# Batch 1's block-diagonal keys in a decoder layer: copied by transfers, or multiplied out by two engines

## The chip, the cores and the metric

One Trainium2 chip, all 8 cores. The batch of 32 is split into 8 times 4, and each core runs the same program on its own four batch entries (batch 0 to 3 below), without any exchange between the cores. The metric is the device time in microseconds of the slowest core; lower is better. A core has TensorE (matmuls and transposes, into PSUM), VectorE, ScalarE, GpSimd and SyncE, which here only issues DMA transfers. In rows of the profile they are PE (PEld for its weight loads), DVE, ACT, POOL and SP.

## What is computed

One decoder layer: self-attention with a learned choice of 64 keys per row, cross-attention to a context of 120 rows, and a mixture of 8 experts, each behind a layer norm and added to the residual. The change is in the cross-attention:

```python
q = split_heads(layernorm(x) @ wq_k + wq_b, 16)       # 16 heads of 16 columns, 256 rows
k = split_heads(ctx @ wk_k + wk_b, 16)                # 120 context rows
v = split_heads(ctx @ wv_k + wv_b, 16)
logits = einsum('bhqd,bhkd->bhqk', q, k) / 4 + (1 - mask) * -1e9
attn = softmax(logits) * group_prob[:, None]
x = x + einsum('bhqk,bhkd->bhqd', attn, v) (heads joined) @ wo_k + wo_b
```

## The kernel before

**Stages in a written order.** The program has two blocks. The first (self_attention) runs the self-attention of the four batches and the first part of batch 0's cross-attention. The second (cross_and_feed) runs the rest of the cross-attention and the experts of all four. In each block the work is cut into stages with names such as c_p.1.2.0: a kind, the batch, and indices. One long list, CROSS_ORDER (L1171) for the second block, gives their order. Each engine walks this list from front to end and executes, for each stage, the instructions that it has in it, in that order; so each engine has one queue that is strictly in order, and an instruction that waits on a semaphore holds up all that stands behind it on its engine. Stages of several engines are linked by semaphores. PSUM banks are filled and drained in turn: the class Fills (L97) makes TensorE wait until a bank's former content was drained.

**Precision.** Matmuls run on pairs of rounded values: a value's high half "h" is a rounded copy, its low half "l" the remainder, and a product is three matmuls (hh, hl, lh). So a tile that feeds TensorE is made by a copy on one engine and a subtraction on another.

**The logits.** The 16 heads have only 16 columns each, so four heads are handled by one matmul: keys are laid out block-diagonally. The tile kbd has, for each half (h, l) and each of two groups c of 128 rows (8 heads of 16 columns), four blocks of 120 context rows; in block j only the rows of the heads with number j modulo 4 hold keys, all others are zero. A stage c_l.k.c.t multiplies 128 query rows with these blocks (64 partitions by 480 columns at a time, six matmuls, L1947) into two PSUM banks of 480 logits each.

**How kbd is filled.** Batch 0's kbd is made in the first block by key_blocks (L277, L280): two multiplies of the keys, repeated four times along the columns, with a 0/1 pattern that marks each block's own rows (in the tile cst at K_BD); VectorE does c=0 and GpSimd c=1. They write zeros too. For batches 1 to 3, GpSimd makes the rounded keys kr in the stage c_kb.k.c (key_halves, L1311: a copy, L1317, a wait on its own semaphore, and a subtraction, L1318), and then SyncE, in the same stage, issues eight transfers (L1370), one for each head's 16 rows, that copy the keys of both halves into the head's block; the zeros between stay. TensorE waits in c_l for all of a group's transfers (blocks_ready, L1308).

**The order around the change.** This is the part of the list in which it lies:

```python
c_p.0.2.0 c_xb.0 c_kv.1 c_p.0.2.1 c_v.0 c_re.0.0 c_kb.1.0 c_p.0.3.0 c_re.0.1 c_r.0.1 w_down.0.0 c_kb.1.1
c_rb.0.0 c_p.0.3.1 c_ns.2.1 c_ol.0.0 c_o.0.0 c_rb.0.1 c_o.0.1 c_ng.1 c_oh.0.0 c_ol.0.1 c_w.0 c_oh.0.1 c_ns.2.2
w_down.0.1 c_n2.0.0 w_down.0.2 c_s.1.0.0 ... c_l.1.0.0
```

What the stages are, with the lines that the rows name:

- c_kv.1 (L1715 to L1730): VectorE adds the bias to batch 1's keys and values (kf, vf) and signals GpSimd.
- c_p.0.i.t: TensorE transposes batch 0's softmax weights (L1959), VectorE multiplies them by the group probabilities (L1769).
- c_r.0.f: VectorE's reciprocal of the softmax sums (L1762); c_re.0.f: GpSimd spreads it over the heads' columns (L1431) once it is there; c_rb.0.f: TensorE transposes that (L1966).
- c_o.0.f: TensorE's weights times values (L1982), once all c_p of its heads were multiplied; c_ol.0.f: VectorE scales the result (L1782); c_oh.0.f: its halves, by ScalarE (L1541) and then GpSimd (L1437).
- w_down.0.n: the halves of the experts' last weights, by ScalarE (L1482) and GpSimd (L1403).
- c_w.0: TensorE's output projection of batch 0 (twelve matmuls, L1895), once both c_oh.0.f are done; drained by VectorE.
- c_l.1.f.t, c_s.1.i.t, c_e.1.i.t: batch 1's logits on TensorE (L1947), their mask and row minimum on VectorE (L1751), the exponentials on ScalarE (L1522). TensorE's c_l.1.0.0 comes directly behind c_w.0 in its own queue.

Of the kernel before, what the change touches and what calls it, by code (L numbers as in the profile page):

```python
# [7 lines left out]
F = mybir.dt.float32  # L8
R = mybir.dt.float32r
I32 = mybir.dt.int32  # L10
ALU = mybir.AluOpType
# [5 lines left out]
P = 128  # L17
T = L // P
# [32 lines left out]
LC = 120  # L51
HX, DX = 16, 16
HPT = P // DX
HC = 4
# [27 lines left out]
K_BD = K_ESB + E  # L82
# [128 lines left out]
def self_attention(nc, keep, both, x, w1, k1, rope, ident, w2, ctxt, gp, mask, k2, batches=B):  # L211
# [958 lines left out]

CROSS_ORDER = ordered("""  # L1171
    c_ns.2.0 c_e.0.2.0 c_e.0.2.1 c_p.0.0.0 c_e.0.3.0 c_p.0.0.1 c_p.0.1.0 c_e.0.3.1 c_r.0.0 c_ct.1 c_p.0.1.1
    c_p.0.2.0 c_xb.0 c_kv.1 c_p.0.2.1 c_v.0 c_re.0.0 c_kb.1.0 c_p.0.3.0 c_re.0.1 c_r.0.1 w_down.0.0 c_kb.1.1
    c_rb.0.0 c_p.0.3.1 c_ns.2.1 c_ol.0.0 c_o.0.0 c_rb.0.1 c_o.0.1 c_ng.1 c_oh.0.0 c_ol.0.1 c_w.0 c_oh.0.1 c_ns.2.2
    w_down.0.1 c_n2.0.0 w_down.0.2 c_s.1.0.0 c_n2.0.1 c_ns.2.3 c_n2.0.2 c_s.1.0.1 c_n2.0.3 c_s.1.1.0 c_n2.0.4
    c_l.1.0.0 c_s.1.1.1 c_n2.0.5 c_e.1.0.0 c_e.1.0.1 c_n2.0.6 c_n2.0.7 c_e.1.1.0 c_n2.0.8 c_v.1 c_n2.0.9 c_e.1.1.1
# [43 lines left out]
def cross_and_feed(nc, keep, both, ctxt, gp, mask, out, w2, batches=B):  # L1220
# [6 lines left out]
    with ExitStack() as ctx:  # L1227
# [78 lines left out]


        def blocks_ready(eng, k, c):  # L1308
            eng.wait_ge(kbd_in[c], 16 * HPT * k)

        def key_halves(eng, unit, link, k, c):  # L1311

            eng.wait_ge(kf_ready, k + 1)
            if k > 1:

                eng.wait_ge(kbd_in[c], 16 * HPT * (k - 1))
            link(unit.tensor_copy(kr["h"][:, c, :], kf[:, c, :]))  # L1317
            unit.tensor_tensor(kr["l"][:, c, :], kf[:, c, :], kr["h"][:, c, :].bitcast(F), ALU.subtract)\  # L1318
                .then_inc(kr_done[c], 1)
# [3 lines left out]
        @block.sync  # L1323
        def _(sp):
            def rows(t, k):
                return t[k].rearrange("(t p) c -> p t c", p=P)

            def fetch_context(k):
                sp.dma_start(cin, ctxt[k].rearrange("(c p) l -> p c l", p=P)).then_inc(ctx_in, 16)

            def fetch_mask(k):
                sp.dma_start(mi[:, :, :], rows(mask, k)).then_inc(mi_in, 16)

            def store(k, parts=1):
                n = T // parts
                for t in range(T):

                    ff.wait_drained(sp, ("f_dn", k, t))
                    if t % n == n - 1:
                        here = slice(t + 1 - n, t + 1)  # L1340
                        sp.dma_start(rows(out, k)[:, here, :], ob[:, here, :]).then_inc(stored, 16)


            for s in stages:
                kind, k, a = s[0], s[1], s[2:]
                if kind == "c_ct":
                    if k + 1 < batches:

                        sp.wait_ge(both.ctt_ready, k + 1)
                        fetch_context(k + 1)  # L1350
                elif kind == "c_ng":
                    if k + 1 < batches:

                        sp.wait_ge(neg_ready, k + 1)
                        fetch_mask(k + 1)
                elif kind == "c_p":
                    if a == (NIT // T - 1, T - 1) and k + 1 < batches:

                        fc.wait_drained(sp, s)
                        sp.dma_start(gpt[0:LC, :], gp[k + 1]).then_inc(gp_in, 16)  # L1360
                elif kind == "c_kb":
                    if k:
                        c, = a

                        sp.wait_ge(kr_done[c], k)
                        if k > 1:
                            fc.wait_full(sp, ("l", k - 1, (c + 1) * HPT // HC - 1, T - 1))
                        for j in range(HPT):
                            own = slice(j * DX, (j + 1) * DX)
                            sp.dma_start(kbd_all[own, :, c, j % HC, :].bitcast(F), both.kr_all[own, :, c, :].bitcast(F)).then_inc(kbd_in[c], 16)  # L1370
                elif kind == "f_dn":
                    t, = a
                    if t == T - 1 and k + 1 < batches:
                        store(k)
            store(batches - 1, T)

            sp.wait_ge(stored, (batches - 1 + T) * 16)

        @block.gpsimd
        def _(pool):  # L1380
            own = [0]

            def link(ins):
                own[0] += 1
                ins.then_inc(s_own["pool"], 1)

                pool.wait_ge(s_own["pool"], own[0])

            nc.gpsimd.memset(vpad[:, :, :, :], 0.0).then_inc(zeroed, 1)

            pool.wait_ge(const_in, 16)

            pool.wait_ge(zeroed, 1)

            for s in stages:
                kind, k, a = s[0], s[1], s[2:]
                if kind == "w_down":


                    n, = a  # L1400
                    here = slice(n * DN_CH, (n + 1) * DN_CH)
                    pool.wait_ge(down_hi, n + 1)
                    nc.gpsimd.tensor_tensor(dn["l"][:, here], dn_raw[:, here], dn["h"][:, here].bitcast(F), ALU.subtract)\  # L1403
                        .then_inc(down_split, 1)
                elif kind == "c_norm":


                    pool.wait_ge(guess, NG * (k - 1))
                    for n in range(3):
                        link(nc.gpsimd.tensor_tensor(nt[:, :], rstd[:, :], rstd[:, :], ALU.mult))  # L1410
                        link(nc.gpsimd.tensor_tensor(nt[:, :], nt[:, :], var[:, :], ALU.mult))
                        link(nc.gpsimd.tensor_scalar(nt[:, :], nt[:, :], -0.5, 1.5, ALU.mult, ALU.add))
                        i = nc.gpsimd.tensor_tensor(rstd[:, :], rstd[:, :], nt[:, :], ALU.mult)
                        if n < 2:
                            link(i)
                        else:
                            i.then_inc(rstd_ready, 1)
                elif kind == "c_kb":

                    key_halves(pool, nc.gpsimd, link, k, *a)  # L1420
                elif kind == "c_ct" and k > 1:

                    pool.wait_ge(ctt_hi, k + 1)
                    nc.gpsimd.tensor_tensor(ctt["l"], cin, ctt["h"].bitcast(F), ALU.subtract).then_inc(both.ctt_ready, 1)
                elif kind == "c_re":
                    f, = a
                    pool.wait_ge(rsc_ready, k * CT + f + 1)
                    if k or f:
                        fc.wait_full(pool, ("c_rb",) + divmod(k * CT + f - 1, CT))

                    nc.gpsimd.tensor_copy(rs.rearrange("p t (h d) -> p t h d", d=DX),  # L1431
                                          rsc[:, :, :].unsqueeze(3).broadcast_to([P, T, HPT, DX])).then_inc(rs_ready, 1)
                elif kind == "c_oh":
                    f, = a

                    pool.wait_ge(ox_hi, k * CT + f + 1)
                    nc.gpsimd.tensor_tensor(ox["l"][:, f, :], of[:, f, :], ox["h"][:, f, :].bitcast(F), ALU.subtract)\  # L1437
                        .then_inc(ox_ready, 1)
                elif kind == "c_v":


                    pool.wait_ge(kf_ready, k + 1)
                    if k:

                        fc.wait_full(pool, ("c_o", k - 1, CT - 1))
                    for c in range(CT):
                        blocks = vpad[0:LC, c, :, :].rearrange("p (i j) (v d) -> p i (j v) d", j=2, d=DX)[:, :, 0:4:3, :]
                        ins = nc.gpsimd.tensor_copy(blocks, vf[0:LC, c * P:(c + 1) * P]
                                                    .rearrange("p (i j d) -> p i j d", j=2, d=DX))
                    ins.then_inc(v_ready, 1)  # L1450
                elif kind == "c_xb":

                    if k:

                        fc.wait_drained(pool, ("c_w", k - 1))
                    nc.gpsimd.tensor_tensor(xb[:, :, :], x1[:, k, :, :],
                                            cst[:, K_XOB:K_XOB + C].unsqueeze(1).broadcast_to([P, T, C]),
                                            ALU.add).then_inc(xb_ready, 1)
                elif kind == "f_hh":

                    e, = a

                    pool.wait_ge(hr_hi, k * E + e + 1)
                    nc.gpsimd.tensor_tensor(hr["l"][:, e, :], hf[:, e % 4, :], hr["h"][:, e, :].bitcast(F), ALU.subtract)\  # L1464
                        .then_inc(hr_ready, 1)
# [123 lines left out]
        def _(dve):  # L1589
# [97 lines left out]
            for s in stages:  # L1687
# [27 lines left out]
                elif kind == "c_kv":  # L1715
# [12 lines left out]
                                                       cst[0:LC, K_XVB:K_XVB + C], ALU.add), s)  # L1728
                    fc.wait_drained(dve, s)
                    dve.sem_inc(kf_ready, 1)  # L1730
                elif kind == "c_q":

                    f, = a
# [452 lines left out]
```

## Time and profile before

| what | us |
|---|---|
| median of 3 runs | 407.13 (406.19 to 407.66) |
| the profiled execution, its own time | 407.14 |
| its span, first to last instruction, slowest core (core 1) | 405.4 |
| spans of the other cores | 402.2 to 404.4; core 2 has 404.4 |

Busy share of the span on core 1: TensorE 91%, its weight loads 78%, VectorE 85%, ScalarE 66%, GpSimd 52%. The mean granted clock of TensorE is 0.97 of full speed. Times in rows are microseconds from the start of the span, on core 1 if nothing else is said. A busy engine is not by that a bound: what counts is which wait ends last at the place in question. The second block begins at about 250, and the part of the list printed above runs from there to about 280. In a row of the timeline, "x2" joins two instructions that follow each other, its time is that of both, and the bracket at the end gives the idle time in front of the row and what ended it.

### The profile page before, as it was taken

The numbers are of one execution on the slowest core, as the hardware profiler recorded it, in microseconds if no ns is written. First come the engines' busy times: TensorE is split into PE (matmuls) and PEld (weight loads), VectorE is DVE, ScalarE is ACT, GpSimd is POOL, SyncE is SP. The second block draws the span as 40 slices with busy tenths as digits, with TensorE's granted clock in tenths as the row PEclk, the third lists the DMA queues.
The fourth block names the chain that finished last, engine by engine and source line by source line (L and its number), as shares of the span: only waits on it lengthen the run. The fifth ranks groups of instructions, "written<-read, shape, count | busy, mean of one in ns | idle before, by whom it ended". The sixth has DMA issues, their size and how long they took to land. (4 is left out here: it accounts for less than half of the span.)

```text
span 405.4 us, 9965 instructions; the slowest of 8 cores (402.2 to 405.4 us)
## 1 busy us (share of the span) xinstructions
PE 368.5 (91%) x3040; PEld 316.9 (78%) x3040; DVE 343.8 (85%) x1429; ACT 266.7 (66%) x871; POOL 211.4 (52%) x354
## 2 busy tenths in 40 slices
PE   0758899999999999999999797869999999999896
PEld 0648888879888888887898567647988988899795
DVE  2599999898899989999999775768999999898592
ACT  2554599845898559885789886545757747665231
POOL 2277377873476825698685973434082228007022
PEclk9988999999999999999999999957999999999999
DMA  7950300020001100000200103020001001000000
GB/s 186 302 155 2 79 2 2 2 79 2 2 2 20 60 2 2 2 1 2 53 5 14 27 0 117 9 44 12 2 21 30 28 14 27 27 2 2 26 2 27
DMA packets 10400, 14.13 MB, mean 35 GB/s; under 512 B 5004, under 2 KB 7916, under 8 KB 10220
## 3 DMA queue, kind: packets, MB, share of 16 engines
q1 hardware_dynamic: 10348, 13.49, 12.4%
q8 instruction: 26, 0.43, 0.4%
q14 instruction: 26, 0.21, 0.2%
HBM read 11.70 MB, written 1.05 MB: 31 GB/s over the span
## 5 line engine op out<-in xcount | busy, mean ns | idle before, releaser
L458 POOL TENSOR_TENSOR s_sm<-s_sm,s_rinv 128x512 f32<-128x512 f32 x64 | 67.3, 1076 | 23.1 <-DVE s_rinv L912 23.1
L621 ACT ACTIVATE s_sm<-s_sm,s_nm 128x256 f32<-128x256 f32 x128 | 63.5, 505 | 4.9 <-DVE s_nm L903 4.7
L903 DVE CUSTOM_DVE_ANT_0 s_sm<-s_ps,s_mb 128x256 f32<-128x256 f32 x128 | 47.6, 418 | 5.7 <-PE s_ps L1123 3.3
L1522 ACT ACTIVATE w_raw<-w_raw,nmx 128x120 f32<-128x120 f32 x112 | 42.5, 383 | 8.1 <-DVE nmx L1751 7.0
L635 ACT ACTIVATE s_pt<-s_ps 128x512 f32<-128x512 f32 x64 | 36.9, 595 | 9.6 <-PE s_ps L1123 8.6
L1895 PE MATMUL x_ps<-x_x2th,wh 128*128 128x256 f32 (+1 forms) x136 | 39.8, 293 | 1.7 <-DVE x_x2tl L1630 1.7
L1895 PE MATMUL x_ps<-x_x2tl,wh 128*128 128x256 f32 (+1 forms) x136 | 38.4, 282 | 0.0
L1895 PE MATMUL x_ps<-x_x2th,wl 128*128 128x256 f32 (+1 forms) x136 | 38.3, 281 | 0.0
L1123 PE MATMUL s_ps<-idn,s_sm 128*128 128x128 f32 x256 | 37.7, 278 | 0.6 <-DVE s_nm L903 0.5
L1464 POOL TENSOR_TENSOR x_hrl<-x_hf,x_hrh 128x256 fp32r<-128x256 f32 x32 | 22.8, 738 | 25.8 <-ACT x_hrh L1578 25.5
L944 PE MATMUL s_ps<-s_pt,s_va 128*64 128x256 f32 x256 | 34.5, 391 | 1.8 <-DVE s_nm L903 1.1
L1123 PEld LDWEIGHTS s_ps<-idn,s_sm 128*128 128x128 f32 x256 | 28.4, 140 | 8.3 <-issue 4.7
L467 POOL TENSOR_TENSOR s_otl<-s_on,s_oth 128x256 fp32r<-128x256 f32 x32 | 23.4, 741 | 18.3 <-ACT s_oth L648 18.2
L944 PE MATMUL s_ps<-xnth,wh 128*128 128x256 f32 x96 | 29.8, 310 | 1.8 <-issue 1.7
L944 PE MATMUL s_ps<-wh,xnth 128*128 128x384 f32 (+1 forms) x80 | 29.2, 365 | 1.6 <-DVE xntl L733 1.5
L1895 PEld LDWEIGHTS x_ps<-x_x2th,wh 128*128 128x128 f32 (+1 forms) x136 | 24.8, 183 | 4.4 <-DVE x_x2tl L1630 2.7
L944 PE MATMUL s_ps<-xntl,wh 128*128 128x256 f32 x96 | 28.2, 294 | 0.0
L944 PE MATMUL s_ps<-xnth,wl 128*128 128x256 f32 x96 | 28.1, 293 | 0.0
L450 POOL TENSOR_TENSOR s_rs<-front_f,s_t 128x320 f32<-128x320 f32 x32 | 27.9, 871 | 0.0
L841 DVE MAX8 s_top<-front_f 128x8 f32<-128x256 f32 x64 | 26.2, 418 | 0.4
L944 PE MATMUL s_ps<-wl,xnth 128*128 128x384 f32 (+1 forms) x80 | 26.4, 330 | 0.0
L944 PE MATMUL s_ps<-wh,xntl 128*128 128x384 f32 (+1 forms) x80 | 26.3, 329 | 0.0
(234 smaller groups left out, 1270.3 us busy)
## 6 DMA issues: line engine op xcount, KB each, us to landing
w_raw<-in_w SPq DMA_DIRECT2D x8, 385.0 KB, 4.7
s_pt<-in_w SPq DMA_DIRECT2D x3, 512.0 KB, 8.8
s_g1t<-in_w SPq DMA_DIRECT2D x2, 512.0 KB, 10.4
s_sm<-in_w SPq DMA_DIRECT2D x2, 512.0 KB, 12.4
w_raw<-in_w SPq DMA_DIRECT2D x1, 1024.0 KB, 6.6
x<-in_x SPq DMA_DIRECT2D x1, 768.0 KB, 13.8
kbd<-front_r SPq DMA_DIRECT2D x48, 15.0 KB, 1.8
out_dram<-x_ob SPq DMA_DIRECT2D x3, 256.0 KB, 2.2
```

The lines of the kernel that those rows point to most:

```text
L450: nc.gpsimd.tensor_tensor(rs[:, g % 2, t, 0:ROT], t1[:, t, :], t2[:, t, :], ALU.add).then_inc(summed, 1)
L458: nc.gpsimd.tensor_tensor(two, two, rinv[:, u % DEEP, 2 * j:2 * j + 2].unsqueeze(2) .broadcast_to([P, 2, L]), ALU.mult).then_inc(pr_ready[ ...
L467: nc.gpsimd.tensor_tensor(to[1], on[:, u % 2, :, :], to[0].bitcast(F), ALU.subtract)\
L621: ins = nc.scalar.activation(sm[:, u % DEEP, h, :], sm[:, u % DEEP, h, :], ACT.Exp, bias=nm[:, u % DEEP, h:h + 1], scale=-1.0, accum_out=r ...
L635: fb.drained(nc.scalar.activation(pt[:, u % 2, :, j * 2 * P:(j + 1) * 2 * P], fb.bank(s)[:, :].rearrange("p (k n) -> p k n", k=T), ACT.Cop ...
L841: nc.vector.max(top8[:, t, :], score[:, t, :]).then_inc(topped[t], 1)
L903: ins = nc.vector.tensor_tensor_reduce(out=sm[:, u % DEEP, h, :], in0=fb.bank(s)[:, i * L:(i + 1) * L], in1=mb[:, t, :], scale=-SCALE, sca ...
L944: return nc.tensor.matmul(out, lhs, rhs, start=start, stop=stop)
L1123: ins = nc.tensor.transpose(fb.bank(s)[:, o:o + P], sm[:, u % DEEP, 2 * j + i, c * P:(c + 1) * P], idn[:, :])
L1464: nc.gpsimd.tensor_tensor(hr["l"][:, e, :], hf[:, e % 4, :], hr["h"][:, e, :].bitcast(F), ALU.subtract)\
L1522: ins = nc.scalar.activation(lm[:, t, h, :], lm[:, t, h, :], ACT.Exp, bias=nmx[:, t, h:h + 1], scale=-1.0, accum_out=sm[:, t, h:h + 1])
L1895: ins = nc.tensor.matmul(out, lhs(a, c), rhs(b, c), start=(n == 0), stop=(n == last))
```

## The change

Batch 1's kbd is made as batch 0's is, by two multiplies each on VectorE (c=0) and GpSimd (c=1), in two new stages c_kd.1.0 and c_kd.1.1 that follow c_kb.1.0 and c_kb.1.1 in the list. SyncE issues no transfers for batch 1. Waits that counted batch 1's transfers now count the multiplies: c_l.1, and GpSimd's c_kb.2, which overwrites kr. Batches 2 and 3 go on with transfers.

```diff
 CROSS_ORDER = ordered("""
     ...
-    c_p.0.2.0 c_xb.0 c_kv.1 c_p.0.2.1 c_v.0 c_re.0.0 c_kb.1.0 c_p.0.3.0 c_re.0.1 c_r.0.1 w_down.0.0 c_kb.1.1
+    c_p.0.2.0 c_xb.0 c_kv.1 c_p.0.2.1 c_v.0 c_re.0.0 c_kb.1.0 c_kd.1.0 c_p.0.3.0 c_re.0.1 c_r.0.1 w_down.0.0 c_kb.1.1 c_kd.1.1
...
         def blocks_ready(eng, k, c):
-            eng.wait_ge(kbd_in[c], 16 * HPT * k)
+            if k == 1:
+                eng.wait_ge(both.kbd_ready[c], 2)
+            else:
+                eng.wait_ge(kbd_in[c], 16 * HPT * (k - 1))
+
+        def key_blocks(unit, c):
+            for half in "hl":
+                ins = unit.tensor_tensor(
+                    kbd[half][:, c, :, :], kr[half][:, c, :].bitcast(F).unsqueeze(1).broadcast_to([P, HC, LC]),
+                    cst[:, K_BD:K_BD + HC].unsqueeze(2).broadcast_to([P, HC, LC]), ALU.mult)
+            ins.then_inc(both.kbd_ready[c], 1)

         def key_halves(eng, unit, link, k, c):
             eng.wait_ge(kf_ready, k + 1)
-            if k > 1:
-                eng.wait_ge(kbd_in[c], 16 * HPT * (k - 1))
+            if k == 2:
+                eng.wait_ge(both.kbd_ready[c], 2)
+            elif k > 2:
+                eng.wait_ge(kbd_in[c], 16 * HPT * (k - 2))
...
                 elif kind == "c_kb":                         # SyncE
-                    if k:
+                    if k > 1:
                         c, = a
                         sp.wait_ge(kr_done[c], k)
...
+                elif kind == "c_kd":                         # GpSimd
+                    c, = a
+                    if c % 2:
+                        pool.wait_ge(kr_done[c], k)
+                        key_blocks(nc.gpsimd, c)
...
+                elif kind == "c_kd":                         # VectorE
+                    c, = a
+                    if c % 2 == 0:
+                        dve.wait_ge(kr_done[c], k)
+                        key_blocks(nc.vector, c)
```

## Rows read from the trace of the kernel before

**Rows 1.** The page: the chain that ended last, shares by line.

```profile
PE x_ps L1895 13%; PE x_ps L2047 4%; PE x_ps L1959 3%; PE x_ps L1947 2%; PE x_ps L2033 1%; PE x_ps L1982 1%; POOL x_hrl L1464 1%; SPq L1370 1%; ACT w_raw L1522 1%; DVE w_raw L1751 1%; PE x_ps L1907 1%; DMA kbd<-front_r 1%; DVE x_gs L1841 1%; PE x_ps L1966 0%; DVE x_x2tl L1630 0%
```

**Rows 2.** The same chain in order of time, 259 to 269: start, us, what.

```profile
259.00 0.41 POOL front_r L1318
259.42 0.75 SPq L1370
...
264.58 2.39 DMA kbd<-front_r
267.01 1.58 PE x_ps L1947 x5
...
268.75 0.28 DVE w_raw L1751
```

**Rows 3.** Timeline of TensorE, 258 to 273: start, us, engine, line, instruction.

```profile
258.65 0.62 PE L1959 MATMUL x_ps<-idn,w_raw 128*120 128x128 f32 x4
...
261.05 1.07 PE L1982 MATMUL x_ps<-x_ptc,x_vpad 120*32 120x256 f32 x16
264.05 0.39 PE L1895 MATMUL x_ps<-wh,x_oxh 128*128 128x256 f32 x1 [1.93 <-POOL x_oxl L1437]
...
265.48 0.42 PE L1895 MATMUL x_ps<-wh,x_oxl 128*128 128x256 f32 x1
267.01 2.77 PE L1947 MATMUL x_ps<-kbd,front_r 64*128 64x480 f32 x12 [1.11 <-DMA kbd<-front_r]
271.36 1.11 PE L1959 MATMUL x_ps<-idn,w_raw 128*120 128x128 f32 x4 [1.58 <-ACT w_raw L1522]
```

**Rows 4.** Timeline of GpSimd, 260 to 264, and ScalarE's last stage c_oh of batch 0.

```profile
260.23 0.40 POOL L1431 COPY w_raw<-x_rsc 128x256 f32<-128x256 f32 x1 [0.84 <-DVE x_rsc L1762]
260.59 1.28 POOL L1403 TENSOR_TENSOR wl<-w_raw,wh 128x512 fp32r<-128x512 f32 x1
261.81 0.35 POOL L1317 CAST front_r<-front_f 128x120 fp32r<-128x120 f32 x1
262.23 0.40 POOL L1318 TENSOR_TENSOR front_r<-front_f,front_r 128x120 fp32r<-128x120 f32 x1
262.59 1.41 POOL L1437 TENSOR_TENSOR x_oxl<-x_x2n_norm,x_oxh 128x256 fp32r<-128x256 f32 x2
...
262.65 0.42 ACT L1541 ACTIVATE x_oxh<-x_x2n_norm 128x256 fp32r<-128x256 f32 x1 [0.80 <-DVE x_x2n_norm L1782]
```

**Rows 5.** Timeline of VectorE, 258 to 260.

```profile
258.72 1.29 DVE L1769 TENSOR_TENSOR x_ptc<-x_ps,k 120x512 f32<-120x512 f32 x2 [0.21 <-DVE front_f L1727]
259.93 0.24 DVE L1762 RECIPROCAL x_rsc<-sums 128x16 f32<-128x16 f32 x1
```

**Rows 6.** Timelines of VectorE and GpSimd: batch 0's multiplies and what follows.

```profile
228.34 1.22 DVE L280 TENSOR_TENSOR kbd<-front_r,front_f 128x480 fp32r<-128x480 f32 x2
229.49 0.41 DVE L926 SCALAR_TENSOR_TENSOR s_on<-s_g1t,s_ps 128x256 f32<-128x256 f32 x1
...
232.79 1.93 POOL L280 TENSOR_TENSOR kbd<-front_r,front_f 128x480 fp32r<-128x480 f32 x2
234.68 1.43 POOL L467 TENSOR_TENSOR s_otl<-s_on,s_oth 128x256 fp32r<-128x256 f32 x2
```

**Rows 7.** Busy us by stretch: PE, PEld, DVE, ACT, POOL, granted clock, DMA, GB/s.

```profile
264.00:266.00 2.00, 1.85 (x12) 1.55 (x12) 0.07 (x1) 0.10 (x1) 2.00 (x2) 0.85 0.12 30
...
276.00:278.00 2.00, 2.00 (x10) 1.59 (x10) 1.94 (x5) 0.74 (x2) 1.43 (x5) 0.50 0.01 1
278.00:280.00 2.00, 2.00 (x14) 0.91 (x14) 1.76 (x11) 0.29 (x2) 1.41 (x8) 0.74 0.26 61
280.00:290.00 10.00, 10.00 (x94) 8.92 (x91) 8.65 (x56) 7.61 (x33) 1.85 (x3) 1.00 0.01 2
...
330.00:340.00 10.00, 9.57 (x92) 7.30 (x91) 9.37 (x35) 4.43 (x14) 5.41 (x10) 1.00 0.07 18
```

**Rows 8.** Timeline of TensorE on core 2: the twelve matmuls of c_l.1.0.0 and c_l.1.0.1.

```profile
267.07 1.57 PE L1947 MATMUL x_ps<-kbd,front_r 64*128 64x480 f32 x12 [1.16 <-DMA kbd<-front_r]
```

More of the change, by code:

```diff
@@ L1361, in _ @@
                 elif kind == "c_kb":
-                    if k:
+                    if k > 1:
                         c, = a
                         sp.wait_ge(kr_done[c], k)
-                        if k > 1:
-                            fc.wait_full(sp, ("l", k - 1, (c + 1) * HPT // HC - 1, T - 1))
+                        fc.wait_full(sp, ("l", k - 1, (c + 1) * HPT // HC - 1, T - 1))
                         for j in range(HPT):
```

## The prediction, made before the change was run

> **What bounds the kernel now.** I read first the chain that ended last, grouped by line [rows 1]. Most of it is matmuls of TensorE (L1895, L2047, L1959), but two small entries belong to the keys' copies: the issue of transfers by SyncE (L1370, 1%) and the landing of one (DMA kbd<-front_r, 1%). The same chain in order of time [rows 2] shows that both are batch 1's: the halves of its keys for c=0 are done at 259.41, eight issues run from 259.42, the last lands at 266.97, and c_l.1.0.0, the first logits of batch 1, starts at 267.01. Its first softmax step on VectorE, c_s.1.0.0, follows at 268.75. Taken alone this says that 7.6 us hang on the transfers, and that is how the view misleads.
>
> So I went to each engine's own rows. TensorE [rows 3] was not idle until 267.01: in its order c_w.0 (the output projection of batch 0, twelve matmuls of L1895) stands ahead of c_l.1.0.0, starts at 264.05 and ends at 265.90. The transfer cost TensorE the 1.11 us from 265.90 to 267.01 and no more. And c_w.0 itself waited 1.93 us for GpSimd (L1437). Why GpSimd was late stands in [rows 4]: from 260.23 it goes without a gap through c_re.0.1 (L1431), w_down.0.0 (L1403), c_kb.1.1 (L1317, L1318), c_oh.0.0 and c_oh.0.1 (L1437), and ends at 264.00; ScalarE had the input of the last one ready at 263.07, so the queue of GpSimd is the last to end. The first of these, c_re.0.1, waited for VectorE's reciprocal c_r.0.1 (L1762) at 259.93, and that stands behind two multiplies of c_p.0.2.1 and c_p.0.3.0 which VectorE issues without a pause from 258.72 [rows 5]. So **the second path** is VectorE c_p.0.3.0, c_r.0.1, GpSimd c_re.0.1 to c_oh.0.1, TensorE c_w.0. It ends only 1.11 us ahead of the transfers.
>
> What comes after c_l.1.0.0 is tied to it: VectorE's c_s, ScalarE's exponentials, and TensorE's transposes that wait for ScalarE at 271.36 [rows 3]. Behind that TensorE has nothing spare: of the seven stretches of 10 us from 280 to 350 the first has it busy for 10.00 us and the least busy one, from 330, for 9.57 [rows 7]. A delay at c_s.1.0.0 is therefore expected at the end in full.
>
> **The change part by part.**
>
> *Transfers out.* SyncE loses 16 issues, of which only the eight of c=0 lay on the chain, and their landing. Worth: the 1.11 us of TensorE's wait [rows 3], as c_w.0 stands in front. The loads that stand behind them on SyncE's queue (group probabilities, a mask) start earlier; no wait in [rows 3 to 5] names them.
>
> *Two multiplies on VectorE (c_kd.1.0), put ahead of c_p.0.3.0.* They do the same as batch 0's (L280): 1.22 us for the pair, and the next instruction starts 229.49 - 228.34 = 1.15 us after the first [rows 6]. They must first wait for c_kb.1.0 of GpSimd, done at 259.41 [rows 2]; with 0.06 us allowed for the signal they start at 259.47. VectorE would have started c_p.0.3.0 at 259.32 (258.72 + 1.29, less one of 0.69) [rows 5]. After: 259.47 + 1.15 = 260.62. Behind the waiting instruction stand c_p.0.3.0, c_r.0.1 and c_p.0.3.1, so all move by **+1.30 us**, and GpSimd, which waits for c_r.0.1, moves with them.
>
> *Two multiplies on GpSimd (c_kd.1.1), put between c_kb.1.1 and c_oh.0.0.* The pair took 1.93 us in batch 0, and the next instruction started 234.68 - 232.79 = 1.89 us behind the first [rows 6]. It follows the second instruction of c_kb.1.1 (262.23 before, 0.40 long, 263.53 to 263.93 now), after 0.07 for GpSimd's own signal (as between the two instructions of c_kb.1.1, 262.16 to 262.23): 264.00 to 265.89. Before, c_oh.0.0 started 0.36 us behind that instruction's start; now 2.36. So **+2.00 us**. Nearest other row for a two-input operation of GpSimd: 1.28 us for 512 columns at L1403 [rows 4], 1.20 for 480, 2.4 for the pair. Ends 1.9 and 2.4; I take the row of the same instruction.
>
> By the Trainium skill (GPSIMD Engine Reference, 4.1 Engine selection) a two-input elementwise operation belongs on VectorE, as GpSimd takes about twice as long; that rule speaks against this half of the change. The rows here show 1.93 against 1.22, a factor of 1.6; at twice, the pair would be 2.44 and the sum 0.5 us higher.
>
> *Together.* c_oh.0.1 ends at 264.00 + 1.30 + 2.00 = 267.30, and c_w.0 starts at 267.35 instead of 264.05: +3.30 us. The keys of c=0 are complete at 260.7 and those of c=1 at 266.0 (needed only for c_l.1.1.0, which stands behind the transposes of 271.36), so nothing of theirs is waited for any more, and c_l.1.0.0 follows c_w.0 directly: 3.30 - 1.11 = **+2.19 us**.
>
> *The clock.* TensorE stands idle for 1.93 us ahead of c_w.0 now, and the granted clock falls from 1.00 to 0.50 (2.4 to 1.2 GHz) during c_w.0: 0.85 on average from 264 to 266, still 0.50 from 276 to 278, 0.74 from 278 to 280 and 1.00 from there on [rows 7]. With the change c_o.0.1 (L1982), which ends at 262.12 now [rows 3] and waits for c_p.0.3.1, ends about 263.4; the idle time ahead of c_w.0 grows from 1.93 to 3.9 us, so I expect c_w.0 at the lower level. Price: four transposes of the same kind took 0.62 us at the higher and 1.11 us at the lower level [rows 3], a factor of 1.8; c_w.0's 1.85 us, a few matmuls of which were already slow, would become about 2.8: **+1.0 us** (bounds 0, if the clock holds, and 1.5). c_l.1.0.0 ran at the lower level already, and its start just behind c_w.0 instead of from rest saves about 0.15.
>
> The Trainium skill states (TensorE: Matmul & The Clock Gate, Part 1) that the throttled level is the default and that activity releases it, which the fall behind the idle stretch agrees with; without the fall the sum would be 1.0 lower.
>
> *Sum.* +1.30 + 2.00 - 1.11 + 1.0 - 0.15 = **+3.05 us** at c_s.1.0.0, and the same at the end. The profiled execution took 407.14 us (span 405.4 on core 1, 1.7 around it), equal to the median of the runs, 407.13. Forecast: 407.14 + 3.05 = **410.2 us**. Without the clock's term: 409.2. The other cores show the same order of work; on core 2, where c_l.1.0.0 ran at the higher clock before (1.57 against 2.77 us for twelve matmuls [rows 8]), the delay would be larger, but it starts from a span 1.0 us shorter (404.4 against 405.4).
>
> **Rivals.**
>
> *A, faster: the inserted work is covered and only the wait for the transfer goes.* Its place is GpSimd between c_kb.1.1 and c_oh.0.0. If c_oh.0.1 ends less than 1.1 us later than now, c_l.1.0.0 starts earlier. Price: up to 1.11 us at c_l.1.0.0, and up to 0.6 more if the clock then holds through its first half (as on core 2), so 406.0 to 405.4. For it: the chain's 1% + 1%. Against it: GpSimd has no gap from 260.23 to 264.00 [rows 4], and both insertions lie ahead of c_oh.0.1 in its order. Chance 0.06.
>
> *B, no change: the delay comes, but the clock gives it back.* If TensorE has longer stretches without gaps (c_w.0 and c_l.1.0.0 now touch), the clock may return before the stretch that TensorE alone bounds, from 276 to 279 [rows 7], which runs at half speed now: 1.4 us back. With c_w.0 at full clock as well, +3.05 - 1.0 - 1.4 leaves about +0.6: 407.8. Against it: it must happen on the slowest of eight cores. Chance 0.10.
>
> *C, much slower: the clock stays low longer or GpSimd's pair is dearer.* The pair at 2.4 adds 0.5, c_w.0 at its upper bound 0.5, and 2 us more at the lower level behind 279 cost 1.0: 412.2. Chance 0.10.
>
> **How the numbers follow.** The forecast has 0.74, with its own range from +1.4 (c_w.0 and c_l.1.0.0 at the higher clock, less 1.0 and 0.6) to +4.1 (GpSimd's pair at 2.4 and c_w.0 at its upper bound, plus 0.5 and 0.5): 408.5 to 411.2. Taking in most of C and the upper edge of B the range becomes **408.2 to 411.8**, about 8 in 10. A difference under 0.3%, 1.2 us, cannot be told from none. Faster by more: most of A, 0.05. Within: B and the rest of A, 0.11. Slower: 0.84.
>
> **What would show it.** In the changed profile: no transfer kbd<-front_r before 290; a pair of multiplies of 1.2 us on VectorE near 259.5 and one of 1.9 us on GpSimd near 264; c_re.0.1 later by 1.3; c_oh.0.1 ending near 267.3; TensorE waiting for L1437 about 3.9 us, not for a transfer; c_l.1.0.0 close behind c_w.0; c_s.1.0.0 near 271.8; from 280 on the same rows, moved. I am wrong if c_w.0 starts before 265.5, if the multiplies run beside other work of GpSimd's queue, or if the gap between the two kernels shrinks after 280.

## The result and the profile after

The changed kernel took **411.02 us** (median of 4 runs, 409.91 to 411.25) against 407.39 for the kernel before in the same sessions: +3.63 us, ratio **1.0087**, 95% interval 1.0072 to 1.0103. The profiled execution took 411.25 us, with a span of 409.5 on its slowest core, now core 5. In the changed kernel the lines have moved: the multiplies are L1318 on both engines, key_halves L1332 and L1333, c_re L1450, w_down L1417, c_oh L1456, c_w.0 L1919, c_l L1971, c_s L1775. Core 5 stands some 0.06 us from where core 1 stood before (its halves for c=0 start at 259.06, against 259.00 in [rows 2]), so times can be set side by side.

The chain that ended last, in order of time, core 5 (start, us, what):

```profile
260.06 0.65 DVE kbd L1318
260.72 0.60 DVE x_ptc L1793
261.31 0.17 DVE x_rsc L1786
...
261.54 0.40 POOL w_raw L1450
261.94 1.24 POOL wl L1417
...
264.01 1.93 POOL kbd L1318 x2
265.94 0.33 POOL x_oxl L1456
...
267.36 2.94 PE x_ps L1919 x12
```

What to see: where [rows 2] had SyncE's issues and a landing transfer, the chain now runs through both pairs of multiplies, the whole of GpSimd's queue and c_w.0. What the prediction called the second path is the first.

The timelines of VectorE, GpSimd and TensorE on core 5, which answer to [rows 3 to 6]:

```profile
259.49 1.23 DVE L1318 TENSOR_TENSOR kbd<-front_r,front_f 128x480 fp32r<-128x480 f32 x2
260.63 0.68 DVE L1793 TENSOR_TENSOR x_ptc<-x_ps,k 120x512 f32<-120x512 f32 x1
...
261.54 0.40 POOL L1450 COPY w_raw<-x_rsc 128x256 f32<-128x256 f32 x1 [2.08 <-DVE x_rsc L1786]
...
264.01 1.93 POOL L1318 TENSOR_TENSOR kbd<-front_r,front_f 128x480 fp32r<-128x480 f32 x2
265.90 1.40 POOL L1456 TENSOR_TENSOR x_oxl<-x_x2n_norm,x_oxh 128x256 fp32r<-128x256 f32 x2
...
262.36 1.89 PE L2006 MATMUL x_ps<-x_ptc,x_vpad 120*32 120x256 f32 x16
267.36 0.58 PE L1919 MATMUL x_ps<-wh,x_oxh 128*128 128x256 f32 x1 [3.10 <-POOL x_oxl L1456]
...
270.21 2.70 PE L1971 MATMUL x_ps<-kbd,front_r 64*128 64x480 f32 x12
```

c_l.1.0.0 carries no bracket: it waits for no transfer and for no key. The wait in front of c_w.0 is 3.10 us instead of the 3.9 expected, because c_o.0.1 (L2006) itself ran at half speed on this core, 1.89 us against 1.07. On cores 0, 1, 3 and 6, where it took 1.07, the wait is 3.93 to 3.94.

The windows of core 5, which answer to [rows 7] (the third figure from the right is the granted clock):

```profile
266.00:268.00 2.00, 0.65 (x3) 0.65 (x4) 0.00 (x0) 0.21 (x1) 2.00 (x3) 0.50 0.01 4
...
274.00:276.00 2.00, 0.65 (x4) 0.41 (x4) 2.00 (x21) 2.00 (x12) 0.00 (x0) 1.00 0.00 0
276.00:278.00 2.00, 1.40 (x6) 1.00 (x7) 1.69 (x10) 2.00 (x13) 0.00 (x0) 0.53 0.00 0
...
280.00:282.00 2.00, 2.00 (x10) 1.00 (x9) 1.94 (x6) 0.30 (x1) 1.42 (x7) 0.50 0.35 58
...
284.00:294.00 10.00, 10.00 (x94) 9.23 (x93) 9.07 (x58) 7.18 (x32) 1.65 (x2) 1.00 0.01 2
```

All of c_w.0 lies at the lower level. The clock does come back early, by 274, as rival B supposed, but it falls again at 276 and is low until past 282, so that nothing is given back on this core. On cores 1 and 7 the second low stretch is over by 280. From 284 to 294 TensorE has no gap.

**A ruler for the experiments.** The whole time of a run differs by one to two us from one execution to the next, and the steps looked for are of that size. Within one execution they are sharp: on each core I take the start of GpSimd's c_kb.1.0 (its cast of front_r, 258.69 on core 5), which lies ahead of everything that was edited, and measure from it the starts of c_w.0 and c_l.1.0.0 on TensorE, of c_s.1.0.0 on VectorE, and the end of the span; the table holds the means over the cores of the profiled execution, and beside them the ratio to the kernel before. Cores of a die whose clock was held down throughout an execution are left out, and where this left too few runs for an interval, there is no ratio.

| kernel | c_w.0 | c_l.1.0.0 | c_s.1.0.0 | end | cores | ratio (95%) |
|---|---|---|---|---|---|---|
| before | 5.42 | 8.34 | 9.83 | 145.70 | 8 | |
| the change | 8.67 | 11.53 | 13.27 | 149.91 | 8 | 1.0087 (1.0072 to 1.0103) |
| e1: both pairs later | 6.29 | 8.73 | 10.78 | 146.44 | 8 | 1.0017 (0.9999 to 1.0035) |
| e2: GpSimd's pair later | 6.91 | 9.63 | 11.68 | 147.24 | 8 | 1.0032 (1.0018 to 1.0047) |
| e3: VectorE's pair later | 8.17 | 11.02 | 12.76 | 149.42 | 6 | none |
| e4: c=0 alone, later | 6.29 | 8.61 | 10.28 | 146.80 | 6 | 1.0007 (0.9991 to 1.0023) |
| e5: e1, VectorE's pair later still | 5.42 | 8.24 | 9.97 | 146.41 | 6 | none |
| e6: the change, gaps filled | 8.68 | 10.29 | 11.80 | 147.13 | 6 | none |
| e7: e5, gaps filled | 5.43 | 8.25 | 9.95 | 144.56 | 4 | none |
| e8: before, gaps filled | 5.44 | 8.31 | 9.41 | 144.05 | 8 | 0.9940 (0.9914 to 0.9967) |
| e9: c=0 by ScalarE, GpSimd's pair later | 5.42 | 7.23 | 9.24 | 145.17 | 8 | 0.9983 (0.9961 to 1.0004) |
| e10: e9, gaps filled | 5.43 | 7.04 | 9.22 | 143.79 | 8 | 0.9914 (0.9893 to 0.9935) |
| e11: GpSimd's pair alone, in place | 7.42 | 10.28 | 11.90 | 147.93 | 8 | 1.0017 (0.9995 to 1.0038) |
| e12: e10, one addition earlier | 5.43 | 7.04 | 8.55 | 143.30 | 8 | 0.9918 (0.9899 to 0.9938) |

### The profile page after: what moved, and what is told of

The parts are those of the page before. It is cut to its first block and busy times, and to the rows that moved or that the text cites. A ratio compares the mean times of both kernels' runs of the same rounds, so it can differ in the third digit from the quotient of the medians.

```text
span 409.5 us, 9953 instructions; the slowest of 8 cores (407.0 to 409.5 us)
## 1 busy us (share of the span) xinstructions
PE 370.3 (90%) x3040; PEld 318.4 (78%) x3040; DVE 344.6 (84%) x1431; ACT 266.8 (65%) x871; POOL 213.3 (52%) x356
## 5 line engine op out<-in xcount | busy, mean ns | idle before, releaser
L1919 PE MATMUL x_ps<-x_x2th,wh 128*128 128x256 f32 (+1 forms) x136 | 40.0, 294 | 1.7 <-DVE x_x2tl L1649 1.7
L1919 PE MATMUL x_ps<-x_x2tl,wh 128*128 128x256 f32 (+1 forms) x136 | 38.5, 283 | 0.0
L1919 PE MATMUL x_ps<-x_x2th,wl 128*128 128x256 f32 (+1 forms) x136 | 38.4, 282 | 0.0
L1919 PEld LDWEIGHTS x_ps<-x_x2th,wh 128*128 128x128 f32 (+1 forms) x136 | 24.8, 183 | 4.4 <-DVE x_x2tl L1649 2.7
```

The lines of the kernel that those rows point to most:

```text
L1919: ins = nc.tensor.matmul(out, lhs(a, c), rhs(b, c), start=(n == 0), stop=(n == last))
```

## The experiments

The theory to be tested was the prediction's sum: each pair delays c_w.0 by its own length, because it stands ahead of c_oh.0.1 in an in-order queue without gaps; the missing transfer gives back 1.1 us; the clock adds 1. The rivals: that the multiplies cost something by themselves wherever they stand, and that the transfers' wait was worth nothing.

### Is it the place? Both pairs, or one of them, moved off the path (e1 to e3)

e1 moves c_kd.1.0 behind VectorE's c_ol.0.1 and c_kd.1.1 behind GpSimd's c_oh.0.1; e2 moves only GpSimd's, e3 only VectorE's.

```diff
-    ... c_kb.1.0 c_kd.1.0 c_p.0.3.0 c_re.0.1 c_r.0.1 w_down.0.0 c_kb.1.1 c_kd.1.1
-    ... c_oh.0.0 c_ol.0.1 c_w.0 c_oh.0.1 c_ns.2.2
+    ... c_kb.1.0 c_p.0.3.0 c_re.0.1 c_r.0.1 w_down.0.0 c_kb.1.1
+    ... c_oh.0.0 c_ol.0.1 c_kd.1.0 c_w.0 c_oh.0.1 c_kd.1.1 c_ns.2.2
```

> Both pairs of multiplies stand later in the list: VectorE's behind c_ol.0.1, where VectorE waits for TensorE, and GpSimd's behind c_oh.0.1. My theory (what costs is the place of the multiplies ahead of c_w.0, not the multiplies): c_oh.0.1 ends at 264.0 and c_w.0 starts at 264.05 as before the change, c_l.1.0.0 follows at 265.9 without the 1.1 us for the transfer; 1.1 us faster than the kernel before, ratio 0.997. Rival 1 (the multiplies cost engine time wherever they stand): slower than before by 1.2 to 3.1 us, ratio 1.003 to 1.008. Rival 2 (the wait for the transfer was hidden anyway): the same as before, ratio 1.000.

> VectorE's pair stays ahead of c_p.0.3.0, GpSimd's moves behind c_oh.0.1. My theory: only VectorE's 1.3 us lie on the path; c_w.0 starts at 265.35, c_l.1.0.0 at 267.2 instead of 267.0; 0.2 us slower than before if the clock holds in c_w.0 and 1.2 if it falls ahead of it, ratio 1.0005 to 1.003. Rival (GpSimd's order does not matter, VectorE's wait for the keys is the whole cost): as slow as the changed kernel, ratio 1.009.

> GpSimd's pair stays between c_kb.1.1 and c_oh.0.0, VectorE's moves behind c_ol.0.1. My theory: GpSimd's 2.0 us lie on the path; c_oh.0.1 ends at 266.0, c_w.0 starts at 266.05, c_l.1.0.0 0.9 us later than before, plus 1.0 if c_w.0 runs at the lower clock: 0.9 to 1.9 us slower than before, ratio 1.002 to 1.005. Rival (VectorE's delay alone makes the loss): faster than before by 1.1 us, ratio 0.997.

Most of the delay is the place: e1 has 1.0017 where the change has 1.0087. But nothing was gained over the kernel before, though none of batch 1's transfers was left, and e3 came out at +2.75 us at c_w.0, not at GpSimd's own 2.0, and at +2.68 at c_l.1.0.0, where 0.9 to 1.9 had been expected. Why is seen on e1's core 0, where the two multiplies of VectorE and the two subtractions of c_oh on GpSimd fall together. The timeline, single instructions:

```profile
260.54 0.65 DVE L1318 TENSOR_TENSOR kbd<-front_r,front_f 128x480 fp32r<-128x480 f32 x1
...
261.11 1.19 DVE L1318 TENSOR_TENSOR kbd<-front_r,front_f 128x480 fp32r<-128x480 f32 x1
...
260.60 1.19 POOL L1456 TENSOR_TENSOR x_oxl<-x_x2n_norm,x_oxh 128x256 fp32r<-128x256 f32 x1
...
261.74 1.14 POOL L1456 TENSOR_TENSOR x_oxl<-x_x2n_norm,x_oxh 128x256 fp32r<-128x256 f32 x1
```

VectorE's first multiply, there first, takes 0.65 us as always. GpSimd's first subtraction, issued 0.06 us later, takes 1.19 instead of 0.73 and ends 0.60 us after VectorE's first; VectorE's second takes 1.19 and ends 0.51 us after GpSimd's first; GpSimd's second ends 0.58 us after that. **Each waits until the other's instruction is over: they take turns.** So c_oh ends 0.87 us later and c_w.0 starts at 6.29 instead of 5.42. The Trainium skill (SBUF — State Buffer, "SBUF: two separate sides") says that VectorE with two SBUF inputs and GpSimd share a port pair under an exclusive lock, which is held for a whole instruction and not divided; these four rows agree with it. The clock adds to e1's loss: TensorE's wait ahead of c_w.0 grows from 1.93 to 2.80 us, and from c_w.0 to c_l.1.0.0, which now touch, it is 1.86 to 2.86 us by core, 2.44 on the mean, where c_w.0 took 1.85 before. The turns are seen again in e3, on core 4, where the two pairs of multiplies meet:

```profile
262.34 2.68 POOL L1318 TENSOR_TENSOR kbd<-front_r,front_f 128x480 fp32r<-128x480 f32 x2
...
262.16 2.01 DVE L1318 TENSOR_TENSOR kbd<-front_r,front_f 128x480 fp32r<-128x480 f32 x2
```

2.68 instead of 1.93 for GpSimd: those 0.75 us and its own 2.00 make the 2.75 of e3. In the changed kernel itself the pairs have their usual 1.23 and 1.93, so this is no part of its loss.

e2 leaves only VectorE's pair in place. On six of its eight cores c_w.0 starts at 6.66 to 6.68: +1.25 us for that pair alone. On cores 4 and 7 it is 7.63 to 7.64, as c_o.0.1 ran at half speed there (core 4: 1.94 us instead of 1.07). The ratio, 1.0032, is at the upper end of what was expected, and far from the 1.009 of the rival.

### GpSimd's half alone (e11)

```diff
-    ... c_kb.1.0 c_kd.1.0 c_p.0.3.0 c_re.0.1 c_r.0.1 w_down.0.0 c_kb.1.1 c_kd.1.1
+    ... c_kb.1.0 c_p.0.3.0 c_re.0.1 c_r.0.1 w_down.0.0 c_kb.1.1 c_kd.1.1
...
-            if k == 1:
+            if k == 1 and c == 1:
                 eng.wait_ge(both.kbd_ready[c], 2)
...
```

(and SyncE's transfers of batch 1 stay for c=0.)

> Only GpSimd's half of the change, in its place (c=1 between c_kb.1.1 and c_oh.0.0); c=0 goes by transfers as before, VectorE has no pair. Theory: GpSimd's pair takes 1.93 us without VectorE's beside it (2.68 where VectorE's ran at the same time), c_oh.0.1 ends 2.0 us later, c_w.0 starts near 266.05 and ends near 267.9, past the transfer's landing near 267.0, so that c_l.1.0.0 starts 0.9 us later, or up to 1.9 with c_w.0 at the lower clock: +0.9 to +1.9 us, ratio 1.002 to 1.005, mean span at full clock 404.8 to 405.8. Rival (the prediction's terms do not add up so; GpSimd's half alone costs the full 3 us or nothing): 406.5 and more, or 403.9.

Timelines of GpSimd and TensorE, core 0:

```profile
262.56 1.93 POOL L1318 TENSOR_TENSOR kbd<-front_r,front_f 128x480 fp32r<-128x480 f32 x2
264.45 1.40 POOL L1455 TENSOR_TENSOR x_oxl<-x_x2n_norm,x_oxh 128x256 fp32r<-128x256 f32 x2
...
265.91 0.58 PE L1918 MATMUL x_ps<-wh,x_oxh 128*128 128x256 f32 x1 [3.93 <-POOL x_oxl L1455]
```

The pair is 1.93 again, and c_w.0 starts at 7.42: +2.00 us. With e2's 1.25 the two make 3.25, and the changed kernel has 8.67 - 5.42 = 3.25. The terms add up. Here c_w.0 is all at the lower clock too, and c_l.1.0.0 is 1.94 us late, the upper end of what was expected. The ratio, 1.0017 with 1 inside its interval, is lower than that delay alone would make (1.94 of 407 is 0.48%, above the interval's end of 0.38%); I trust the rows for the size.

### Where did the transfer's 1.1 us go? (e4, e5, e9)

e4 lets VectorE do c=0 behind c_ol.0.1 and leaves c=1 to transfers. e5 is e1 with VectorE waiting for the end of c_oh.0.1:

```diff
+                        dve.wait_ge(ox_ready, CT * k)
                         key_blocks(nc.vector, c)
```

> Only c=0 is multiplied, by VectorE behind c_ol.0.1; c=1 goes by transfers as in the kernel before, and GpSimd has no multiplies. My theory (nothing waits for c=1's keys): as the kernel with both pairs late, 1.1 us faster than before, ratio 0.997. Rival (the transfers of c=1 still hold up something, as the loads behind them on SyncE's queue): the same as before, ratio 1.000.

> As the kernel with both pairs late, but VectorE's pair waits until GpSimd's c_oh.0.1 is done, and so runs beside c_w.0. My theory, amended by the first four runs (a pair of multiplies on VectorE that runs beside two-input work of GpSimd slows both; that, and not the order, took the gain of the kernel with both pairs late): GpSimd's two c_oh take 1.41 us again instead of 2.27, c_w.0 starts 1.6 us behind the start of c_oh.0.0, c_l.1.0.0 follows c_w.0 at once: 1.1 us faster than the kernel before, ratio 0.997. Rival (the late place costs by itself, through c_w.0's drain on VectorE behind the multiplies): c_oh at 1.41 us but the softmax steps no earlier than before, ratio 1.000 or above.

Both missed the gain. e4 meets c_oh just as e1 does (c_w.0 at 6.29). e5 spares c_oh, c_w.0 is back at 5.42, but now VectorE's pair meets GpSimd's. Timelines of TensorE, GpSimd and VectorE, core 3:

```profile
262.45 0.38 PE L1920 MATMUL x_ps<-wh,x_oxh 128*128 128x256 f32 x1 [1.93 <-POOL x_oxl L1456]
...
265.27 2.16 PE L1972 MATMUL x_ps<-kbd,front_r 64*128 64x480 f32 x12 [0.45 <-DVE kbd L1318]
...
262.35 2.35 POOL L1318 TENSOR_TENSOR kbd<-front_r,front_f 128x480 fp32r<-128x480 f32 x2
...
262.50 2.72 DVE L1318 TENSOR_TENSOR kbd<-front_r,front_f 128x480 fp32r<-128x480 f32 x2 [1.49 <-POOL x_oxl L1456]
```

VectorE's pair takes 2.72 us, and c_l.1.0.0 waits for it instead of for the transfer. It still starts 0.10 us earlier than in the kernel before, yet c_s.1.0.0 is 0.14 later. That fits e5's rival: c_w.0's drain stands behind the pair on VectorE. In e5 the low clock holds TensorE back as well; in e7, which is e5 with TensorE's gaps filled (see below) and a granted clock of 1.00 here, the rival's wait shows alone. Timelines of VectorE and TensorE, core 2:

```profile
264.16 2.71 DVE L1318 TENSOR_TENSOR kbd<-front_r,front_f 128x480 fp32r<-128x480 f32 x2 [1.50 <-POOL x_oxl L1456]
266.80 0.68 DVE L1816 TENSOR_TENSOR x_x2n<-x_ps,x_xb 128x512 f32<-128x512 f32 x1
267.40 0.65 DVE L1625 TENSOR_SCALAR x_var<-mv 128x2 f32<-128x2 f32 x1
267.96 0.74 DVE L1620 BATCH_NORM_STATS2 x_stats<-x_x2n 128x6 f32<-128x256 f32 x2
268.62 0.26 DVE L1776 CUSTOM_DVE_ANT_0 w_raw<-x_ps,x_neg 128x120 f32<-128x120 f32 x1
...
266.93 1.61 PE L1976 MATMUL x_ps<-kbd,front_r 64*128 64x480 f32 x12 [1.12 <-DVE kbd L1318]
```

From the pair through the drain (L1816) to c_s.1.0.0 (L1776) VectorE has no gap. c_s.1.0.0 follows c_l.1.0.0 by 1.69 us, where it takes 1.10 in e8, the kernel before with gaps filled: it waits for VectorE's own queue. So I took VectorE out of it: e9 is e1 with c=0 made behind ScalarE's last c_oh of batch 0 by eight ScalarE activations, each a copy scaled by one column of the 0/1 pattern.

```diff
+                elif kind == "c_kd":                         # ScalarE
+                    c, = a
+                    if c % 2 == 0:
+                        act.wait_ge(kr_done[c], k)
+                        for half in "hl":
+                            for j in range(HC):
+                                ins = nc.scalar.activation(kbd[half][:, c, j, :], kr[half][:, c, :].bitcast(F), ACT.Copy,
+                                                           scale=cst[:, K_BD + j:K_BD + j + 1])
+                        ins.then_inc(both.kbd_ready[c], 1)
```

> All keys of batch 1 are multiplied out, none by VectorE: c=0 by eight ScalarE activations (a copy with a scale per partition) behind ScalarE's last c_oh of batch 0, c=1 by GpSimd's pair behind its last c_oh. Theory (the gain of the missing transfer wait, 1.1 us, was eaten in the runs before by VectorE's two-input multiplies and GpSimd's two-input work slowing each other): GpSimd's c_oh.0.0 and c_oh.0.1 take 1.4 us again, its pair 1.9, c_w.0 starts near 264.05 as in the kernel before, c_l.1.0.0 follows it directly, and the time is about 1.1 us under the kernel before (ratio 0.997; the mean span of the cores at full clock 402.8 against 403.9). Rival (the transfers' wait was covered by something else, so that its removal is worth nothing): ratio 1.000, although c_l follows c_w directly.

On ScalarE the eight take 2.38 us, and the rows around them keep their length: c_oh keeps 1.40 us, GpSimd's pair 1.93, c_w.0 starts at 5.42, and c_l.1.0.0 at 7.23, 1.1 us earlier than before. That settles that the wait was worth 1.1 us at TensorE. In e1 and e4 the turns with GpSimd took 0.87 us of it ahead of c_w.0, and c_w.0 at the lower clock the rest and more (c_l.1.0.0 at 8.73 and 8.61, against 8.34 before); in e5 the turns stretched VectorE's pair. The rival that the multiplies cost something wherever they stand is half right: moved, VectorE's pair still cost 0.87 us through the turns; the same blocks made by ScalarE cost c_w.0 nothing. But of the 1.1 only 0.6 reached c_s.1.0.0 (9.24 against 9.83) and 0.5 the end; the ratio, 0.9983, has both 1 and the expected 0.997 inside its interval.

### The clock's share (e6, e7, e8)

In these kernels TensorE's idle stretches are filled with transposes of a constant into a bank that nothing reads then: work that is no part of the computation.

```diff
+            def fill(n):
+                for _ in range(n):
+                    nc.tensor.transpose(ff.banks[0][:, 0:P], idn[:, :], idn[:, :])
...
+                    if k == 0:            # ahead of c_w
+                        fill(14)
```

e6 is the change with 10 ahead of c_rb.0.1 and 28 ahead of c_w.0; e7 is e5, and e8 the kernel before, with 14 ahead of c_w.0 and 18, 6 and 6 ahead of batch 1's first three transposes.

> The changed kernel with 38 transposes of the identity into an unused PSUM bank on TensorE, 10 ahead of c_rb.0.1 and 28 ahead of c_w.0, where TensorE waits. If the clock's fall costs what the prediction says: c_w.0 runs at the higher level, 1.9 us instead of 2.96, the softmax steps start 1.0 to 1.2 us earlier than in the changed kernel; ratio to before 1.006 instead of 1.009. If the lower clock costs nothing there: ratio 1.009. If the fill is itself in the way: above 1.009.

> As the kernel whose VectorE pair waits for c_oh.0.1, with fill transposes on TensorE ahead of c_w.0 (14) and ahead of the first three c_p of batch 1 (18, 6, 6). If the clock is worth what the rows say (0.6 us in c_l.1.0.0, 1.4 us from 276 to 279): 1.1 + 0.6 + 1.4 = 3.1 us faster than before, ratio 0.992. If only the order counts: ratio 0.997.

> The kernel before, transfers and all, with the same fill transposes (14, 18, 6, 6). If the clock's worth is separate from the change: 0.6 + 1.4 = 2.0 us faster than before, ratio 0.995, and 1.1 us slower than the filled kernel whose VectorE pair waits for c_oh.0.1. If the fills only pay with the multiplies: ratio 1.000.

Timeline of TensorE in e6, core 4:

```profile
263.21 3.28 PE L1936 MATMUL x_ps<-idn 128*128 128x128 f32 x28
267.21 0.39 PE L1919 MATMUL x_ps<-wh,x_oxh 128*128 128x256 f32 x1 [0.73 <-POOL x_oxl L1456]
...
268.83 1.87 PE L1975 MATMUL x_ps<-kbd,front_r 64*128 64x480 f32 x12
```

From c_w.0 to c_l.1.0.0 it is 1.61 us at a granted clock of 1.00; the change has 2.86. So 1.25 us of the changed kernel is c_w.0 at half speed. At c_s.1.0.0 the fills give back 1.47 us (1.0 to 1.2 had been expected), and at the end 2.78 (149.91 to 147.13). They leave the +3.25 at c_w.0 untouched, which separates the two terms. e8 shows that the kernel before, too, had time to gain from the clock: ratio 0.9940, c_w.0 and c_l.1.0.0 where they were, c_s.1.0.0 0.42 earlier, the end 1.65. e7, expected 1.1 us ahead of e8, ends 0.5 behind it. Its c_l.1.0.0 is no later (8.25 against 8.31); its c_s.1.0.0 is (9.95 against 9.41), held by VectorE's queue as shown above.

### Both gains together, and what still held them (e10, e12)

e10 is e9 with e8's fills. e12 moves one stage of e10:

```diff
-    ... c_oh.0.0 c_ol.0.1 c_w.0 c_oh.0.1 c_kd.1.0 c_kd.1.1 c_ns.2.2
+    ... c_oh.0.0 c_ol.0.1 c_ns.2.2 c_w.0 c_oh.0.1 c_kd.1.0 c_kd.1.1
```

> The same, with the idle stretches of TensorE ahead of c_w.0 and ahead of batch 1's first three transposes filled with 14, 18, 6 and 6 transposes of a constant into a bank that nothing reads. If the two gains are separate (transfer wait 1.1 us, clock 2.2 us, the latter as measured with the same fills in the kernel before), the time is 3.1 to 3.4 us under the kernel before, ratio 0.992, mean span of the cores at full clock about 400.6, 1.0 under the kernel before with fills. If the wait for the transfer is only hidden work for the clock (both gains the same), it equals the kernel before with fills: 401.6, ratio 0.9945.

> As e10_act_c0_fill, with one stage of VectorE moved: c_ns.2.2, a two-column addition for batch 2's norm, runs ahead of the drain of c_w.0 instead of behind it. In e10 TensorE had the first logits ready about 1.3 us earlier than the kernel before, but that addition took 0.90 us instead of 0.16, ending together with GpSimd's first 1.26 us subtraction for the experts' weights, and stood ahead of c_s.1.0.0 on VectorE. Theory (it waits for GpSimd's instruction to end, and this ate the rest of the transfer's 1.1 us): c_s.1.0.0 starts 8.4 us after the start of c_kb.1.0 instead of 9.22, TensorE's next waits move with it, and the end comes 0.8 us earlier than in e10: 4.0 us or a little more under the kernel before, ratio 0.990, against the 0.9914 of e10. Rival (something else holds c_s.1.0.0 at 9.2, or what follows absorbs the gain): the same time as e10.

In e10 c_l.1.0.0 starts 1.27 us earlier than in e8, c_s.1.0.0 only 0.19, and the end is 0.26 earlier where 1.0 had been expected. Timelines of GpSimd and VectorE in e10, core 0:

```profile
264.01 2.52 POOL L1417 TENSOR_TENSOR wl<-w_raw,wh 128x512 fp32r<-128x512 f32 x2
...
264.42 0.90 DVE L1634 TENSOR_SCALAR x_var<-mv 128x2 f32<-128x2 f32 x1
...
265.90 0.26 DVE L1779 CUSTOM_DVE_ANT_0 w_raw<-x_ps,x_neg 128x120 f32<-128x120 f32 x1
```

VectorE's addition on two columns (L1634, c_ns.2.2) stands in its queue ahead of c_s.1.0.0. It takes 0.90 us and ends at 265.32, where the first of GpSimd's two subtractions, 1.28 us from 264.01, ends too. In e9 c_w.0 ends at other times, and the same addition takes 0.90, 0.46 and 0.32 us on cores 0, 2 and 3; each time it ends 0.02 to 0.03 us behind GpSimd's first subtraction. In e12 it runs before c_w.0's drain and costs the usual 0.16:

```profile
262.22 0.16 DVE L1634 TENSOR_SCALAR x_var<-mv 128x2 f32<-128x2 f32 x1
...
266.86 0.27 DVE L1779 CUSTOM_DVE_ANT_0 w_raw<-x_ps,x_neg 128x120 f32<-128x120 f32 x1
```

c_s.1.0.0 comes 0.67 us earlier (8.55), and the end 0.49 (143.18 to 143.43 on the eight cores, against 143.72 to 143.91). In these rows the theory holds, with four fifths of its size at c_s.1.0.0 and three fifths at the end. Whole runs do not show it: 0.9918 against 0.9914, where 0.990 had been expected. Both e10 and e12 beat the two kernels of the study, at about 404.0 to 404.4 us; that they beat e8 (404.64) is seen in the executions' rows (0.26 and 0.75 us at the end) and not beyond the intervals of the ratios.

## Why the prediction was right, step by step

The path and its four large terms held; the two small steps behind them, the saving in c_l.1.0.0 and "the same at the end", did not.

- *VectorE's pair, +1.30.* Start 259.49 (259.47 said), next instruction 260.63 (260.62 said). e2 alone: +1.25 at c_w.0.
- *GpSimd's pair, +2.00.* Start 264.01 (264.00), c_oh.0.0 at 265.90 (265.89), 1.93 us long: the row of batch 0 was the price, not the higher one. e11 alone: +2.00.
- *Together +3.30 at c_w.0.* 267.36 (267.35 said); by the ruler 3.25.
- *The transfer's wait, -1.11.* It is gone, and no other took its place, since c_w.0 now ends long after the keys.
- *The clock, +1.0.* From c_w.0 to c_l.1.0.0 it is 2.86 us, against 1.85 of c_w.0 before: right. Against a c_w.0 wholly at full clock (e6) it is 1.25, and the bound of 1.5 held. What I had not seen is that c_o.0.1 slows down too on four cores (2, 4, 5 and 7).
- *The saving of 0.15 in c_l.1.0.0* did not come: from c_l.1.0.0 to c_s.1.0.0 it is 1.74 us on every core after, and 1.74 on five of eight before.
- *The sum.* On core 1 c_s.1.0.0 stood at 10.12, and after at 13.28: +3.16 against 3.05. On cores 2, 6 and 7, which had c_l.1.0.0 at full clock before, it is +3.85 to +3.93: larger, as the prediction said of core 2; the mean is +3.44.
- *"The same at the end."* This step missed by 0.77 us: from c_s.1.0.0 to the end the mean is 136.64 us after and 135.87 before, and the cores spread over 1.3 us in it before and 2.0 after. In e8 and e10, where the granted clock stays at 1.00 for the 18 us behind c_s.1.0.0, the same stretch takes 134.50 to 134.79 on all sixteen cores. By that the gaps and the low clock together cost some 1.3 us of it before and 2.0 after; this is an estimate, as neither of the two is the changed kernel. In the changed kernel the second low stretch lasts until 10.6 us or more behind c_s.1.0.0 on cores 3 to 6, which have 137.2 to 137.6, and until 8 us on cores 1 and 7, which have 135.9 and 135.8; core 0, with some 10 us and 135.5, does not fit, so how the 0.77 comes about stays open.
- *The time.* The runs' +3.63, with an interval from 2.9 to 4.2, holds the sum with and without the 0.77. That 410.2 came so near 411.02 is in part luck: the sum was worked out on core 1, whose span grew by 2.1 us only, and the slowest core is now core 5, whose span grew by 6.7, of which 1.5 lie ahead of everything that was edited.

Rival A (covered, faster) failed as argued: in their place neither pair is covered. Rival B was half right: the clock did return early, and fell again. On core 1, where it is back by 280, the stretch from c_s.1.0.0 to the end became 0.76 us shorter (136.65 to 135.89); on the mean of the cores it became longer. Rival C's dearer pair did not occur in the change, but it does in e3, for a reason that was in none of the rivals.

## What to carry to other kernels

A wait that a chain of waits shows at 7.6 us was worth 1.1 at TensorE, because another queue ended 1.1 us ahead of it, and 0.5 at the end; price a removal by the second path, and put replacing work behind the last instruction of that path, not in front of it. And choose the engine by what runs beside it: two-input work of VectorE and GpSimd on SBUF tiles was not parallel here, so ScalarE, slower at 2.38 us, was the better place. Before shaving a microsecond off a wait, look at the granted clock around it: keeping TensorE busy through the gaps was worth 1.65 us at the end here (e8), the removed wait 0.53 (e9).

## What was unexpected

- VectorE and GpSimd take turns instruction by instruction when both read two SBUF tiles: VectorE's pair of 1.23 us took 1.75, 2.01 or 2.72, GpSimd's 1.93 took 2.35 or 2.68, and its 1.41 took 2.27.
- Even a two-column TENSOR_SCALAR of VectorE waits so: 0.90 us instead of 0.16 beside a 1.28 us subtraction on GpSimd (e10), and 0.16 again once moved (e12).
- Fills in four short gaps took the low clock out of the stretch and gave 0.6% with no other edit (e8).
